# A four-layer graph network on one core: chunk arithmetic moved from GpSimd to VectorE, and unused matmuls moved from one stage to another

### What is the reference?

```python
h = jnp.maximum(_layernorm(x, axis=-1), 0.0)
x = x + _L0_gnn_ref(h, ...)   # twice: agg = segment_sum((h @ W[etype])[src], dst); agg + h @ W_loop + b
h = jnp.maximum(_layernorm(x, axis=-1), 0.0)
x = x + _L1_gnn_ref(h, ...)   # h @ W.T + b, plus its mean over edges; batch norm over nodes; * gamma + beta
h = jnp.maximum(_layernorm(x, axis=-1), 0.0)
x = x + _L2_gnn_ref(h, ...)   # attention, 4 heads: m = segment_max(eij, tgt); ex = exp(eij - m[tgt]); sums / denom
h = jnp.maximum(_layernorm(x, axis=-1), 0.0)
x = x + _L3_gnn_ref(h, ...)   # mean of x[src] over the edges of a destination
```

### What was edited?

Chunk operations of GpSimd in `bn`, `d3`, `f` and `e` become VectorE's (clearing ACC in `f` becomes ScalarE's); beta is added to X in the first four groups of the scatter stage; the 16 unused matmuls a group leave the second gather, and eight a group of the same kind join the maximum stage, after its transposes.

```diff
 # plain_pass, TensorE (second gather, busy = 16; last gather, busy = 0)
                         m.then_inc(s_mm, 1)
-                        for _ in range(busy):
-                            q.matmul(PS[6], LINB[:], bcast(USTB[:].unsqueeze(1), P, 4, P), start=True, stop=True)
 # largest_pass, TensorE
                         pair(r, g, 3)
                         masks(r + 2, g + 2)
+                        for _ in range(K):
+                            q.matmul(PS[6], LINB[:], bcast(USTB[:].unsqueeze(1), P, 4, P), start=True, stop=True)
 # scatter_pass, VectorE
+                        if is_first(j):
+                            q.wait_ge(s_bt, 16)
+                            for n in range(2 * r, min(2 * r + 2, NCH)):
+                                c.inc(q.tensor_tensor(X[:, chunk(n), :], X[:, chunk(n), :], bcast(BET.unsqueeze(1), P, CH, D), ALU.add))
 # batch_norm_stage
-                @block.gpsimd
-                def _(q):
-                    q.wait_ge(s_cnt, 1)
-                    for n in range(1, NCH, 2):
-                        averaged(q, n).then_inc(s_avg, 1)
-                    q.wait_ge(s_g, 32)
-                    for n in range(NCH):
-                        q.tensor_tensor(X[:, chunk(n), :], X[:, chunk(n), :], bcast(BET.unsqueeze(1), P, CH, D), ALU.add).then_inc(s_x, 1)
-                    q.wait_ge(s_x, NCH)
...
-                        if n % 2 == 0:
-                            c.step(averaged(q, n))
-                        else:
-                            q.wait_ge(s_avg, n // 2 + 1)
+                        c.step(q.tensor_tensor(rows_of(n), rows_of(n), bcast(cnt[:, chunk(n)].unsqueeze(2), P, CH, D), ALU.mult))
 # square (d3): the product with gamma, GpSimd before, now ahead of the add to X
-        def by_gamma(q, n):
+        def add_scaled(q, c, n):
             a = ACC[:, chunk(n), 0:D]
-            return q.tensor_tensor(a, a, bcast(HT[:, 0, :].unsqueeze(1), P, CH, D), ALU.mult)
+            c.step(q.tensor_tensor(a, a, bcast(HT[:, 0, :].unsqueeze(1), P, CH, D), ALU.mult))
+            add_to_x(q, c, n)
 # f, VectorE, then ScalarE
-                    q.wait_ge(s_avg, n + 1)
+                    s4 = ACC[:, chunk(n), 0:D].rearrange("p b (h f) -> p b h f", h=HEADS)
+                    c.step(q.tensor_tensor(s4, s4, bcast(MJ[:, chunk(n), :].unsqueeze(3), P, CH, HEADS, HD), ALU.mult))
...
+                    q.wait_ge(s_x, n + 1)
+                    q.copy(ACC[:, chunk(n), :], bcast(ZERO[:, 0:RW].unsqueeze(1), P, CH, RW)).then_inc(s_z, 1)
 # e, VectorE
-                    if n % 2 == 0:
-                        c.step(averaged(q, n))
-                    else:
-                        q.wait_ge(s_avg, n // 2 + 1)
+                    a = ACC[:, chunk(n), 0:D]
+                    c.step(q.tensor_tensor(a, a, bcast(cnt[:, chunk(n)].unsqueeze(2), P, CH, D), ALU.mult))
```

More of the change, by code:

```diff
@@ L753, in build_gnn, with square @@
         PER = len(QUADS) // NCH
-        def square(tag, load, wide, first, prepare=None, scale=None):
+        def square(tag, load, wide, first, prepare=None):
             fresh()
             s_w, s_var, s_std, s_norm, s_ch, s_o = (own(tag + n) for n in ("w", "var", "std", "norm", "ch", "o"))
-            s_h, s_tr, s_ht, s_mm, s_ev, s_p, s_sc = (own(tag + n) for n in ("h", "tr", "ht", "mm", "ev", "p", "sc"))
+            s_h, s_tr, s_ht, s_mm, s_ev, s_p = (own(tag + n) for n in ("h", "tr", "ht", "mm", "ev", "p"))
             evs = 2 if wide > RW else 1
@@ L783, in _ @@
                     q.wait_ge(s_o, 16 * NCH)
-                @block.gpsimd
-                def _(q):
-                    if scale:
-                        for n in range(NCH):
-                            scale(q, n).then_inc(s_sc, 1)
                 @block.scalar
@@ L823, in stats @@
                     def stats(n):
-                        if scale:
-                            q.wait_ge(s_sc, n + 1)
-                        c.step(first(q, n))
+                        first(q, c, n)
                         chunk_stats(q, c, n, s_var)
@@ L949, in gather, with plain_pass @@
                                      bass.IndirectOffsetOnAxis(ap=IDS[:, r, k:k + 1], axis=0)).then_inc(s_got[r], 16)
-        def plain_pass(tag, table, row, w, busy):
+        def plain_pass(tag, table, row, w):
             fresh()
@@ L1007, in body, with ranked_pass @@
                         m.then_inc(s_mm, 1)
-                        for _ in range(busy):
-                            q.matmul(PS[6], LINB[:], bcast(USTB[:].unsqueeze(1), P, 4, P), start=True, stop=True)
                     groups(q, body)
-        def sum_pass(tag, table, row, w, rank):
+        def ranked_pass(tag, table, row, w):
             fresh()
@@ L1016, in sum_pass @@
             s_io = own(tag + "io")
-            s_cs, s_key, s_rk, s_pos, s_rc = (own(tag + n) for n in ("cs", "key", "rk", "pos", "rc")) if rank else [None] * 5
+            s_cs, s_key, s_rk, s_pos, s_rc = (own(tag + n) for n in ("cs", "key", "rk", "pos", "rc"))
             KO = SCR[:].rearrange("p a c -> p (a c)").bitcast(BF16)[:, 0:2 * K * NB].rearrange("p (u k b) -> p u k b", u=2, k=K)
@@ L1037, in _ @@
                 def _(q):
-                    if rank:
-                        c = Chain(q, s_cs)
+                    c = Chain(q, s_cs)
                     q.tensor_copy(IOTP, IOTA[:]).then_inc(s_io, 1)
@@ L1075, in body @@
                         one_hot(q, r, DLOA, g, iota=IOTP).then_inc(s_oh, 1)
[L1076 to L1080, removed]
                         keys(j, r, g)
@@ L1098, in _ @@
                     ring(0)
-                    per = c.n if rank else 0
+                    per = c.n
                     with q.Fori(1, NG // RING) as j:
-                        if rank:
-                            c.at, c.n = per * j, 0
+                        c.at, c.n = per * j, 0
                         ring(j)
-                    if rank:
-                        add_half(q, s_mm, s_add, words_of(q, BREGA, NS - K // 2, K // 2, NB - 1), NG - 1, 1, w)
+                    add_half(q, s_mm, s_add, words_of(q, BREGA, NS - K // 2, K // 2, NB - 1), NG - 1, 1, w)
                 @block.tensor
                 def _(q):
-                    if rank:
-                        q.matmul(RK, ONES[0:EP, :], CNTB[:, 0:NB], start=True, stop=False, skip_group_check=True).then_inc(s_rk, 1)
+                    q.matmul(RK, ONES[0:EP, :], CNTB[:, 0:NB], start=True, stop=False, skip_group_check=True).then_inc(s_rk, 1)
                     def body(j, r, g):
@@ L1114, in body @@
                         q.wait_ge(s_oh, g + 1)
-                        if rank:
-                            q.wait_ge(s_key, g + 1)
+                        q.wait_ge(s_key, g + 1)
                         for h in range(2):
@@ L1121, in body @@
                                 i = g * K + kk
-                                if rank:
-                                    q.matmul(RK, USTB[:], KO[:, r % 2, kk, :], start=False, stop=False, skip_group_check=True).then_inc(s_rk, 1)
+                                q.matmul(RK, USTB[:], KO[:, r % 2, kk, :], start=False, stop=False, skip_group_check=True).then_inc(s_rk, 1)
                                 m = q.matmul(slot(kk)[:, 0:w], OH[:, r % 2, kk, :], G[:, r, kk, 0:w], start=True, stop=True)
@@ L1126, in body @@
                                     m.then_inc(s_mm, 1)
-                                if rank:
-                                    q.wait_ge(s_pos, i + 1)
-                                    q.matmul(RK, LINB[:], KO[:, r % 2, kk, :], start=False, stop=False, skip_group_check=True).then_inc(s_rk, 1)
+                                q.wait_ge(s_pos, i + 1)
+                                q.matmul(RK, LINB[:], KO[:, r % 2, kk, :], start=False, stop=False, skip_group_check=True).then_inc(s_rk, 1)
                     groups(q, body)
@@ L1133, in scatter_pass, with _ @@
             fresh()
-            s_ids, s_oh, s_x, s_tr, s_ot, s_mm, s_cp, s_c = (own(tag + n) for n in ("ids", "oh", "x", "tr", "ot", "mm", "cp", "c"))
+            s_ids, s_oh, s_x, s_tr, s_ot, s_mm, s_cp, s_c, s_bt = (own(tag + n) for n in ("ids", "oh", "x", "tr", "ot", "mm", "cp", "c", "bt"))
             s_sc = [sem(tag + f"sc{r}") for r in range(RING)]
+            BET = HT[:, 1, :]
             with nc.Block() as block:
+                @block.sync
+                def _(q):
+                    q.dma_start(BET, beta.partition_broadcast(P)).then_inc(s_bt, 16)
                 @block.scalar
@@ L1276, in batch_norm_stage @@
             fresh()
-            s_row, s_use, s_cnt, s_avg, s_c, s_s, s_m, s_sq, s_v, s_p, s_r, s_g, s_x = ([own(tag + "row0"), own(tag + "row1")], *(
-                own(tag + n) for n in ("use", "cnt", "avg", "c", "s", "m", "sq", "v", "p", "r", "g", "x")))
-            MEAN, VAR, GAM, BET = HB[:, 0, :], HB[:, 1, :], HT[:, 0, :], HT[:, 1, :]
+            s_row, s_use, s_c, s_s, s_m, s_sq, s_v, s_p, s_r, s_g = ([own(tag + "row0"), own(tag + "row1")], *(
```

(49 more changed lines are left out.)

### Where does the old version spend its time?

How to read it: one execution, slowest core, us unless ns; L and a number is a source line. 1 busy time by engine, 2 the same in 40 slices (tenths; PEclk the granted TensorE clock), 3 DMA queues, 4 the chain that set the end, 5 groups by cost and what they waited for, 6 DMA issues and landing times. The chain is left out here.

```text
span 14118.8 us, 190811 instructions
## 1 busy us (share of the span) xinstructions
PE 9021.1 (64%) x43106; PEld 5952.9 (42%) x43107; DVE 7662.7 (54%) x20225; ACT 1806.2 (13%) x3647; POOL 9171.6 (65%) x9522
## 2 busy tenths in 40 slices
PE   0655555586666665455555968999999993333333
PEld 0344444444444445444444752222224773333333
DVE  6566666643333333333334977777777885333333
ACT  6200000020000002111110011111112552000000
POOL 0177777727777765777775127777775555777776
PEclk9866666688888886655556985555556996655555
DMA  1311111141111111111113743333333333222222
GB/s 38 156 53 53 53 52 53 53 167 53 52 53 53 53 49 56 50 50 49 50 50 91 202 114 102 104 103 104 104 104 107 126 127 88 54 54 54 54 54 65
DMA packets 715959, 1096.12 MB, mean 78 GB/s; under 512 B 181713, under 2 KB 490913, under 8 KB 715892
## 3 DMA queue, kind: packets, MB, share of 16 engines
q0 software_dynamic: 282496, 584.15, 14.7%
q1 hardware_dynamic: 301480, 449.08, 9.4%
q10 hardware_dynamic: 131916, 62.14, 1.7%
HBM read 734.56 MB, written 369.33 MB: 78 GB/s over the span
## 5 line engine op out<-in xcount | busy, mean ns | idle before, releaser
L948 POOL DMA_INDIRECT G<-TAB,IDS x3520 | 3321.1, 943 | 1598.5 <-issue 1065.1
L948 POOL DMA_INDIRECT G<-HROW,IDS x3520 | 3334.0, 947 | 1274.0 <-issue 1112.1
L1006 PE MATMUL PSUM<-G,OH 128*128 128x128 f32 (+1 forms) x7040 | 1492.2, 397 | 2201.7 <-DMA G<-HROW,IDS 1507.9
L995 DVE TENSOR_TENSOR ACC<-ACC,PSUM 128x128 f32 (+1 forms) x3520 | 1017.3, 289 | 2854.9 <-PE PSUM L1006 2415.0
L1006 PEld LDWEIGHTS PSUM<-G,OH 128*128 128x128 f32 x7040 | 1379.5, 300 | 2367.5 <-issue 2180.0
L1198 POOL DMA_INDIRECT MSG<-G,IDS x1760 | 1729.1, 982 | 649.2 <-issue 584.1
L1528 DVE TENSOR_REDUCE SM<-PSUM 128x8 f32<-128x1024 f32 x880 | 1076.7, 1224 | 391.4 <-PE PSUM L1468 368.6
L1185 PE MATMUL PSUM<-ACC,SCR 128*128 x3520 | 818.9, 426 | 626.6 <-ACT SCR L1145 626.6
L1124 PE MATMUL PSUM<-G,OH 128*128 128x128 f32 x3520 | 1201.2, 454 | 0.0
L892 DVE TENSOR_TENSOR OH<-PSUM,DLOA 128x1024 f32<-128x1024 f32 x880 | 1072.7, 1219 | 96.2 <-DVE POSA L1092 61.2
L1468 PE MATMUL PSUM<-SCR,WT 128*128 128x512 bf16 x1760 | 1066.6, 606 | 0.0
(11 more groups left out here) (296 smaller groups left out, 10757.6 us busy)
## 6 DMA issues: line engine op xcount, KB each, us to landing
KEEP<-G SPq DMA_DIRECT2D x220, 528.0 KB, 2.8
G<-KEEP SPq DMA_DIRECT2D x220, 528.0 KB, 3.5
G<-MSG ACTq DMA_DIRECT2D x880, 66.0 KB, 2.2
G<-MSG SPq DMA_DIRECT2D x880, 66.0 KB, 2.1
G<-TAB,IDS POOLq DMA_INDIRECT x3520, 2.5
G<-HROW,IDS POOLq DMA_INDIRECT x3520, 2.5
TAB<-SCR SPq DMA_DIRECT2D x100, 512.0 KB, 2.6
TAB<-OH SPq DMA_DIRECT2D x96, 512.0 KB, 2.6
```

Of the source, the lines that this page charges most:

```text
L948: q.indirect_dma_start(G[:, r, k, 0:row], None, table, bass.IndirectOffsetOnAxis(ap=IDS[:, r, k:k + 1], axis=0)).then_inc(s_got[r], 16)
L995: q.tensor_tensor(a, a, sums(r, k), ALU.add).then_inc(s_add, 1)
L1006: m = q.matmul(sums(r, k), OH[:, r % 2, k, :], G[:, r, k, 0:w], start=True, stop=True)
```

### How fast was the old version?

| | |
|---|---|
| time, median of 3 runs | 14121.67 us (14121.58 to 14122.43) |
| profiled execution, its own time | 14120.6 us |
| profiled execution, span | 14118.8 us |
| TensorE (PE) busy | 9021.1 us (64%) |
| VectorE (DVE) busy | 7662.7 us (54%) |
| ScalarE (ACT) busy | 1806.2 us (13%) |
| GpSimd (POOL) busy | 9171.6 us (65%) |
| mean granted TensorE clock | 0.689 of full |

### What was predicted before the run?

GpSimd's indirect DMAs were taken to bound the second gather, TensorE at 1.2 GHz the maximum stage. Savings of 88 (maximum stage), 25 (batch norm) and 12 us (attention projection, final stages) gave 125 less: 13,997 us, range 13,945 to 14,250.

### Faster or slower?

The kernel needs nearly the same time, 0.35% less.

| | before | after |
|---|---|---|
| time, median of 7 runs | 14121.58 us (14119.66 to 14122.43) | 14072.72 us (14065.76 to 14078.07) |
| ratio, 95% interval | | 0.9965 [0.9954, 0.9977] |
| profiled span | 14118.8 us | 14070.5 us |
| mean granted clock | 0.689 | 0.700 |

The account below looks back on a forecast made before the run.

Parts of the forecast that it names:

- the 88 predicted: Maximum stage: TensorE's limit gives way to the gathers' 9.98 us a group, 0.4 us times 220 groups, 88 us less.
- the sum: Whole kernel: 88 us (maximum stage) + 25 (batch norm) + 12 (attention projection and final stages) = 125 less, 13,997 us.
- eight unused matmuls lift the clock and shorter gaps keep it up: Maximum stage: eight full matmuls in a row each group lift the clock from 0.50; shorter gaps than the second gather's hold it.
- 7 us a group for TensorE: Maximum stage: with the clock lifted, TensorE needs some 7 us a group, VectorE about 8, under the gathers' 9.98.
- the slower outcome: Maximum stage: clock stays at 0.50, eight more matmuls add 4.3 us to each of 220 groups, about 15,020 us; slower 0.25.
- The limit: Maximum stage: once TensorE is faster, the gathers' pace of 9.98 us a group becomes the limit.
- Unused matmuls out of the second gather: Second gather: removing 16 a group is worth nothing, as GpSimd's indirect DMAs pace it; clock falls from 0.84 to about 0.6.
- Chunk arithmetic: Batch norm: VectorE operations take 2.02 us alone, not 5.79 beside GpSimd, about 25 us less; attention projection and final stages perhaps 12.
- Beta beside the scatters: Scatter stage: adding beta there is hidden, counted as nothing in the sum.

### Why was the prediction wrong?

**The outcome.** The kernel got 49 us faster instead of 125, because the unused matmuls held the clock up for only part of each group of the maximum stage, and that stage gained 13 us instead of the 88 predicted. The larger part of the 49 us is the arithmetic taken off GpSimd: the batch norm went from 94.7 to 67.0 us, the stage behind it from 116.1 to 110.9, the end from 38.2 to 34.1, against 6.6 us lost in the scatter stage. The kernel with the new arithmetic and without the unused matmuls was 42.8 us faster than the kernel before on the same chip. That the time still lies within the stated range, 13,945 to 14,250 us, is owed to the width of the range and not to the sum.

**The step that failed: that eight unused matmuls lift the clock and shorter gaps keep it up.** They lift it, and it does not stay: the profile of the changed kernel shows 205 falls in the 217 groups from the third on. In an ordinary group of 10.1 us, a stretch of 4 us around the unused block was granted 0.57 and the other 6.1 us were granted 1.00. The matmuls that were to be cheap ones thus ran mostly at 1.2 GHz themselves: eight took 2.9 to 3.0 us, where eight took 1.89 us in a group that was at the full clock throughout its unused block. When that happened, TensorE came early to the transposes that need VectorE's next scores and waited up to 2.55 us; the clock fell within or after that wait and was down for the rest of the group and into the next. Sixteen groups of 219 lasted 12 us and more in the profiled run. An ordinary group took 10.19 us instead of the 9.98 of the prediction, and the long ones raise the mean to 10.37: each of the two is about half of what is missing. The rows that the prediction rested on had a warning: with sixteen unused matmuls a group the second gather's clock was 0.84 on average, so it fell there too.

The higher clock brought more of the waits behind which it fell. Between 8600 and 10500 us of the profiles TensorE waited 61.6 us for VectorE's steps on the next scores before the change and 171.7 us after it. Each of the 205 falls came in a wait of 0.81 us or more, or at most 2.9 us behind one; with six more unused matmuls a group all 34 falls came within 2.5 us of a wait of 0.92 us or more. But the wait does not decide alone. In the changed kernel 141 of 153 waits of 0.7 to 0.9 us at the full clock were followed by a fall within 4 us, and with the six more, which stand around the wait, none of 13. What TensorE does beside the wait counts as well; which of its matmuls count how much is not shown.

The sum's 7 us a group for TensorE at the full clock was a little low too: the wide matmuls then start 0.32 us apart and not at half of 0.535, which makes 7.7 us with the unused ones (an estimate: sixteen at 0.32 us, 1.8 us for the eight unused ones, 0.8 us for the transposes). That is still below 9.98 us and did not matter.

The time spread with the clock. In a profile of the kernel that has the same maximum stage and adds beta on GpSimd in the batch norm, no group after the second lasted 12 us, and the stage took 24.6 us less; it fits that the runs of the changed kernel spread over 12 us, and those without the unused matmuls over 3 us.

The Trainium skill, "TensorE: Matmul & The Clock Gate", section "HAM oscillation — how this bites in real kernels", describes a loop whose tiles each end in a wait, so that every tile starts at the low clock and pays for it again. The trace agrees in the outcome, a mean of 0.82 with one fall in nearly every group; it differs in the wait, which was for VectorE here and not for a DMA, mostly 0.8 to 1.0 us long, with up to 2.9 us of work between it and the fall.

**What the block has to be was not foreseen either.** The prediction counted eight full matmuls "in a row"; in a row they raised the clock about once a group. The same eight in twos, after each quarter of the group's wide matmuls, gave a mean clock of 0.62 and 12.04 us a group, and the kernel took 14436.2 us: each group that stays at 1.2 GHz pays for all eight and takes 13.39 us. That is part of the slower outcome that the prediction had named, 15,020 us with a clock that never rises. The kernel with the block and six more, in twos after the first three quarters, held 0.94 and took 14042.79 us.

**The limit was right.** The prediction put the floor of the maximum stage at the pace of its gathers, 9.98 us a group. With one of each two wide matmuls left out of the maximum stage, so that TensorE was no limit, a group took 10.00 us and the stage 93 us less than before. The 88 us were there to be had; what is missing is a clock that stays up. That the kernel with fourteen unused matmuls a group got 53 us of them (2322.7 to 2269.3 us) says the same: its groups at the full clock throughout took 9.7 us on average, those in which the clock was down for a part 11.2 us.

**Unused matmuls out of the second gather: right.** They were said to be worth nothing there, since GpSimd's gathers pace the stage. Its clock fell from 0.84 to 0.58 and its pace stayed at 566 gathers in 706 us; everything up to the end of that gather took 0.8 us more.

**Chunk arithmetic: right in mechanism and size.** VectorE's chunk operations were said to be slow beside GpSimd's. Predicted were 25 us in the batch norm and 12 in the later stages; measured were 27.7 there, and 5.2 in the stage behind it, 1.7 up to the end of the last gather and 4.1 at the end. With beta alone put back on GpSimd in the batch norm, where nothing waits for it, VectorE's operations took up to 5.78 us again until GpSimd had ended, and 2.02 us from then on; the stage was 21.7 us longer. It is the engines' running at the same time, not the hand-over, that cost. By the Trainium skill, "SBUF — State Buffer", section "Who interferes with whom", a VectorE instruction with two SBUF inputs contends with a GpSimd instruction that reads SBUF; the trace agrees, with 5.78 against 2.02 us.

**Beta beside the scatters: wrong.** It was put at nothing in the sum, without a reason. The stage became 6.6 us longer, and 6.5 us shorter again in the kernel that took beta out of it. GpSimd's scatter instructions took 1.6 to 2.1 us instead of 0.98 while VectorE added beta, 5.5 us over the first four groups, and the scatters are what paces that stage. The same section of the Trainium skill tells of a probe in which `tensor_tensor` did not stall DMAs. Here it lengthened the issue of the scatters on GpSimd, 0.98 to as much as 2.10 us, and the measurement decides.

**What stays open.** How much the unused matmuls of the maximum stage are worth. Between the two profiles of the kernel before and the changed kernel the stage gained 13 us, but without the unused matmuls it took 2315.5 us, 7 us less than before the change with the same instructions. On one and the same chip, the kernel with the unused matmuls and with beta back on GpSimd took 13.4 us less than the kernel without the unused matmuls, although its batch norm and scatter stage were 15.3 us longer together: there they are worth some 25 to 30 us (an estimate from these times). So they gave more than they cost; how much they gave was not the same in all runs, and why is not shown.

### What carries over to other kernels?

Before you pay for work that only keeps the clock up, ask what the engine will do when the clock is up: here it reached a wait for another engine sooner, the clock fell again, and the added work was paid mostly at the low clock. Price added work at both levels, look where in the loop the clock rises and falls, and measure the limit without TensorE (here 10.00 us a group) to know what can be won at all. Spare time of VectorE is not free beside GpSimd: here VectorE's chunk operation took 5.78 us instead of 2.02 beside GpSimd's, and GpSimd's issue of a scatter up to 2.10 us instead of 0.98 beside VectorE's, which showed in the time, as GpSimd sets that stage's pace.

### What did the runs show of the hardware that was not expected?

- TensorE was 96% busy in the maximum stage before the change and was granted 0.50 throughout; with a block of eight 128-row matmuls a group the mean was 0.82, with the same eight in twos 0.62, with the block and six more 0.94.
- At the full clock the stage's wide matmuls start 0.32 us apart (9005.67, 9005.99), not half of the 0.535 us at the low clock.
- VectorE's queue loads the block numbers of a group into registers at each of the 220 groups of the maximum stage, 0.60 us as a rule (0.59 to 1.43).
- A VectorE operation of 128 x 128 elements, which takes 0.29 us alone, took 3.61 to 3.92 us beside GpSimd's chunk operations of 4.0 us: this is the attention projection before the change.
- An indirect DMA's issue on GpSimd took up to 2.10 us instead of 0.98 while VectorE added beta to a chunk.
